# Attention with the even heads a phase ahead and the value projection beside the scores; routing of the mixture of experts from the first group on

## What was changed

In the attention the scores of one half of the heads are a step of their own. The even heads' scores of phase j+1 are made in the middle of phase j, the odd heads' at the start of phase j+1. The value projection is cut from 4 products of 512 columns for a phase into 32 of 64 columns, which alternate with the scores' products in the other 64 rows of TensorE. The weights are transposed in 16 pieces from 64 rows in place of 8 from 128 rows. Maxima, biases, exponentials and copies follow the new order, the sum of the weights moves into their own phase, and one cast goes from VectorE to ScalarE. In the mixture of experts the routing of the next chunk begins one group earlier, and the products of experts 2 and 3 of the first chunk stand ahead of the last transposes of the attention.

```diff
-            def scores(c, par, j, first=False):
+            def scores(c, j, h, values=None):
                 n = c * CHUNK_BLOCKS + j
...
-                if not first:
-                    pe.wait_ge(att2_e_ready, n)
+                after(pe, att2_e_ready, 2 * (n - 1) + (h + 1))
                 pe.sem_inc(pe_gate, 1)
+                at = slice(h * SEQ, (h + 1) * SEQ)
                 for half in range(2):
-                    for h in range(2):
-                        at = slice(h * SEQ, (h + 1) * SEQ)
-                        mm(score_heads[h][half * SEQ:(half + 1) * SEQ, :], ident_bf[at, at], mask_bf[at, :],
-                           start=True, stop=False, skip_group_check=True)
+                    mm(score_heads[h][half * SEQ:(half + 1) * SEQ, :], ident_bf[at, at], mask_bf[at, :],
+                       start=True, stop=False, skip_group_check=True)
                 for p in range(PAIRS):
                     for half in range(2):
-                        for h in range(2):
-                            at = slice(h * D, (h + 1) * D)
-                            toks = slice((2 * j + half) * SEQ, (2 * j + half + 1) * SEQ)
-                            ins = mm(score_heads[h][half * SEQ:(half + 1) * SEQ, p * SEQ:(p + 1) * SEQ],
-                                     qr[par][p][at, toks], kT2[par][at, toks],
-                                     start=False, stop=(p == PAIRS - 1), skip_group_check=True)
-                ins.then_inc(att2_s_done, 1)
+                        toks = slice((2 * j + half) * SEQ, (2 * j + half + 1) * SEQ)
+                        ins = mm(score_heads[h][half * SEQ:(half + 1) * SEQ, p * SEQ:(p + 1) * SEQ],
+                                 qr[par][p][at, toks], kT2[par][at, toks],
+                                 start=False, stop=(p == PAIRS - 1), skip_group_check=True)
+                    if p == PAIRS - 1:
+                        ins.then_inc(att2_s_done, 1)
+                    if values:
+                        value_part(*values, 1 - h, p)
+
+            def value_part(c, j, r, p):
+                at = slice(r * D, (r + 1) * D)
+                for h in range(2):
+                    ins = mm(values_ps[r][h * SEQ:(h + 1) * SEQ, p * D:(p + 1) * D],
+                             vT2[c % 2][at, (2 * j + r) * SEQ:(2 * j + r + 1) * SEQ], wo_w[at, h, p],
+                             start=(p == 0), stop=(p == PAIRS - 1), skip_group_check=True)
+                if p == PAIRS - 1:
+                    ins.then_inc(vw_done, 1)
...
             def weights_T(c, j, values_ps=values_ps, vw_read=1):
...
-                for half in range(2):
-                    if vw_read:
-                        pe.wait_ge(vw_ready, (n + 1) * 2 + half + 1)
-                    for p in range(half * 4, half * 4 + 4):
-                        ins = nc.tensor.transpose(values_ps[half][:, (p % 4) * P:(p % 4 + 1) * P],
-                                                  p_sc[:, j % 2, p * P:(p + 1) * P], ident[:])
-                    ins.then_inc(pT_done, 1)
+                if vw_read:
+                    pe.wait_ge(vw_ready, (n + 2) * 2)
+                pe.sem_inc(pe_gate, 1)
+                for p in range(PAIRS):
+                    for r in range(2):
+                        at = slice(r * SEQ, (r + 1) * SEQ)
+                        ins = nc.tensor.transpose(values_ps[r][:, p * SEQ:(p + 1) * SEQ],
+                                                  p_sc[at, j % 2, p * P:(p + 1) * P], ident[at, at])
...
             def phase(b, j, par, prev, front, more):      # TensorE
                 f = b + 1
-                scores(b, par, j, not prev and j == 0)
+                scores_values(b, j, 1, (b, j))
                 if j < 3 and front:
                     queries(f, 1 - par, 2 * j + 2)
+                    q_norms(f, 2 * j + 1)
...
-                value_proj(b, par, j, prev or j >= 2)
...
+                if j < 3 or front:
+                    scores_values(*lag(b, j, -1), 0, (b, j))
...
+                if prev or j >= 1:
+                    weights_T(*lag(b, j, 1))
                 if prev or j >= 2:
                     values_out(*lag(b, j, 2))
...
-                if prev or j >= 1:
-                    weights_T(*lag(b, j, 1))
...
             def phase(b, j):                              # GpSimd
-                exp_bias(b, b % 2, j)
+                exp_bias(b, j, 1)
...
+                if b + 1 < CHUNKS or j < 3:
+                    exp_bias(*lag(b, j, -1), 0)
...
-                if b > 0 or j >= 1:
-                    softmax_divide(*lag(b, j, 1))
...
+                softmax_divide(b, j)
...
             def first_group():                            # TensorE, mixture of experts
...
                 weights_of(0, 0, 0)
                 weights_of(0, 0, 1)
+                router(1, 1)
+                hidden_of(0, 0, 2)
+                hidden_of(0, 0, 3)
+                weights_of(0, 0, 2)
+                weights_of(0, 0, 3)
                 weights_T(CHUNKS - 1, 3, last_T_ps, 0)
-                router(1, 1)
                 values_out(CHUNKS - 1, 3)
...
             def gelu_step(c, par, back, front, more):     # VectorE
...
-                    if g == 0 and more:
-                        rows_sum(c + 2)
+                    if g == 0:
+                        if c == 1:
+                            out_var(CHUNKS - 1)
+                        if more:
+                            rows_sum(c + 2)
+                        if front:
+                            route_top(c + 1)
                     if g == 1:
...
-                        if front:
-                            route_top(c + 1)
-                    if g == 2 and front:
-                        route_weights(c + 1)
+                            route_weights(c + 1)
```

More of the change, by code:

```diff
@@ L386, in build @@
         gxT_ready = sem("gxT_ready")
+        gxT_high = sem("gxT_high")
         kn_done = sem("kn_done")
@@ L515, in lag @@
         def lag(b, j, back):
-            return (b, j - back) if j >= back else (b - 1, j - back + CHUNK_BLOCKS)
+            return divmod(b * CHUNK_BLOCKS + j - back, CHUNK_BLOCKS)
         def flat(ap):
@@ L810, in heads, with q_root @@
                 return p_sc[:, j % 2].rearrange("p (h s) -> p h s", s=SEQ)
-            def q_root(c, par, steps):
+            def q_root(c, par):
                 pool.wait_ge(q_rms_in, c + 1)
-                for step in steps:
+                for step in range(NEWTON_STEPS):
                     order(pool.tensor_tensor(q_root_t, q_root_y, q_root_y, ALU.mult))
@@ L881, in phase @@
             def phase(b, j):
-                if j == 3 and b + 1 < CHUNKS:
-                    q_root(b + 1, (b + 1) % 2, range(1))
-                exp_bias(b, b % 2, j)
+                exp_bias(b, j, 1)
                 if j == 0 and b > 1:
                     out_norm(b - 2)
+                if j == 2 and b > 0:
+                    out_rows(b - 1)
+                if j == 3 and b + 1 < CHUNKS:
+                    q_root(b + 1, (b + 1) % 2)
+                if b + 1 < CHUNKS or j < 3:
+                    exp_bias(*lag(b, j, -1), 0)
+                if j == 0 and b + 1 < CHUNKS:
+                    key_square(b + 1)
                 if j == 2 and b + 1 < CHUNKS:
                     key_finish(b + 1)
-                if j == 3 and b + 1 < CHUNKS:
-                    q_root(b + 1, (b + 1) % 2, range(1, NEWTON_STEPS))
                 if b == CHUNKS - 1:
@@ L894, in phase @@
                     if j == 3:
+                        gap_power(0)
+                        rows_scale(1)
                         weight_rest(0)
-                        rows_scale(1)
-                if b > 0 or j >= 1:
-                    softmax_divide(*lag(b, j, 1))
[L899 to L906, removed]
+                        weight_low(0)
+                softmax_divide(b, j)
             key_square(0)
@@ L910, in _ @@
             ln_root(ROT_NORMS)
-            q_root(0, 0, range(NEWTON_STEPS))
+            q_root(0, 0)
+            exp_bias(0, 0, 0)
             for b in range(CHUNKS):
@@ L915, in _ @@
             out_norm(CHUNKS - 2)
-            softmax_divide(CHUNKS - 1, CHUNK_BLOCKS - 1)
             def out_scale(b):
@@ L1268, in _ @@
             pe.wait_ge(moe_w_ready, 1)
-            def scores(c, par, j, first=False):
+            def scores(c, j, h, values=None):
                 n = c * CHUNK_BLOCKS + j
-                if j == 0:
+                par = c % 2
+                if j == 0 and h == 0:
                     pe.wait_ge(kT_ready, c + 1)
                     pe.wait_ge(q_sum_ready, (c + 1) * PAIRS)
-                if not first:
-                    pe.wait_ge(att2_e_ready, n)
+                after(pe, att2_e_ready, 2 * (n - 1) + (h + 1))
@@ L1308, in weights_T, with value_free, scores_values @@
+            def value_free(c, j, r):
+                n = c * CHUNK_BLOCKS + j
+                if j == 0 and r == 0:
+                    pe.wait_ge(vT_ready, c + 1)
```

(163 more changed lines are left out.)

44 lines of the change are left out of this document (13 added, 31 removed).

## What the kernel has to compute

```python
def _L1_attn_ref(x, wq, wkv, wo, q_norm_w, k_norm_w):   # 16 query heads, one key/value head, 64 tokens a sequence
    q = x @ wq.T
    kv = x @ wkv.T
    ...
    q = _rmsnorm(_rope(q), q_norm_w)
    k = _rmsnorm(_rope(k), k_norm_w)
    ...
    scores = jnp.einsum('bqgtd,bqgsd->bqgts', q, k) * scale
    scores = jnp.where(mask[None, None, None], scores, NEG)
    attn = jax.nn.softmax(scores, axis=-1)
    out = jnp.einsum('bqgts,bqgsd->bqgtd', attn, v)
    ...
    return out @ wo.T

def _L1_ffn_ref(x, gamma, beta, Wr, br, W1, b1, W2, b2):  # 8 experts, 2 for each token
    ...
    logits = jnp.einsum('bsd,de->bse', xn, Wr) + br
    top_vals, top_idx = jax.lax.top_k(logits, K)
    w = jax.nn.softmax(top_vals, axis=-1)
    w_full = jnp.einsum('bsk,bske->bse', w, jax.nn.one_hot(top_idx, E, dtype=w.dtype))
    for e in range(E):
        h = jax.nn.gelu(jnp.einsum('bsd,dh->bsh', xn, W1[e]) + b1[e], approximate=False)
        y_e = jnp.einsum('bsh,hd->bsd', h, W2[e]) + b2[e]
        y = y + y_e * w_full[..., e, None]
    return y
h = _layernorm(h + _L1_attn_ref(h, ...), axis=-1)
h = _layernorm(h + _L1_ffn_ref(h, ...), axis=-1)
```

## Where the time went without the edit

| what | value |
| --- | --- |
| time, median of 3 | 2233.86 us |
| the profiled execution's own time | 2234.25 us |
| its span | 2232.4 us |
| TensorE (PE) busy | 2109.0 us, 94% |
| VectorE (DVE) busy | 1494.5 us, 67% |
| ScalarE (ACT) busy | 1245.9 us, 56% |
| GpSimd (POOL) busy | 477.7 us, 21% |
| the chain that ended last | PE 70%, POOL 10%, issue 10%, DVE 6%, ACT 4% |

### One profiled run, no edit

One profiled execution on the slowest core, in us unless ns is written; L12 is line 12 of the kernel. 1 busy time (PEld: TensorE's weight loads), 2 busy tenths in 40 slices (PEclk: granted clock), 3 DMA queues, 4 the chain that ended last, 5 costly groups with the idle time before them and its releaser, 6 DMA issues.

```text
span 2232.4 us, 45743 instructions
## 1 busy us (share of the span) xinstructions
PE 2109.0 (94%) x17072; PEld 1593.9 (71%) x17072; DVE 1494.5 (67%) x2529; ACT 1245.9 (56%) x2695; POOL 477.7 (21%) x806
## 2 busy tenths in 40 slices
PE   6999999999999999999999999998899789997797
PEld 4777777787777777778777777775555566665565
DVE  4666676666666667666666666675666668786465
ACT  2555555555555555555555555554665278888665
POOL 3100000100000000010000001003776335555433
PEclk9999999999999999999999999999999789999799
DMA  3000000000000000000000000000000000000000
GB/s 104 4 2 3 4 2 3 2 4 3 2 4 2 4 4 2 3 2 4 3 2 4 2 3 4 1 1 1 1 2 1 1 2 2 2 3 2 2 9 14
DMA packets 58209, 12.17 MB, mean 5 GB/s; under 512 B 55183, under 2 KB 56911, under 8 KB 57807
## 3 DMA queue, kind: packets, MB, share of 16 engines
q1 hardware_dynamic: 58063, 10.15, 2.6%
HBM read 9.09 MB, written 1.05 MB: 5 GB/s over the span
## 4 chain that ended last, share of the span: by engine, by line
PE 70%; POOL 10%; issue 10%; DVE 6%; ACT 4%; SPq 0%; DMA 0%; POOLq 0%; DVEq 0%; ACTq 0%
PE bank L989 21%; PE bank L982 15%; PE bank L984 14%; PE bank L974 7%; PE bank L966 2%; POOL p_sc L839 2%; PE bank L1288 2%; POOL p_sc L751 1%; PE bank L1316 1%; DVE p_max L2390 1%; PE bank L1174 1%; ACT p_sc L1812 1%; DVE p_sum L2395 1%; POOL ln_rstd L733 1%; DVE bank L2418 1%
## 5 line engine op out<-in xcount | busy, mean ns | idle before, releaser
L2034 DVE SCALAR_TENSOR_TENSOR prod_bd<-bank,neg_b,abar 128x450 f32<-128x450 f32 x684 | 468.6, 685 | 441.3 <-PE bank L989 429.3
L1558 ACT ACTIVATE ah_sb<-bank 128x450 f32<-128x450 f32 x684 | 373.8, 546 | 632.3 <-PE bank L984 632.1
L989 PE MATMUL bank<-ah_sb,w_s 128*128 128x450 f32 x1368 | 628.8, 541 | 0.0
L982 PEld LDWEIGHTS bank<-mix,h_sb 128*128 128x128 f32 x2736 | 466.1, 189 | 192.7 <-issue 178.2
L982 PE MATMUL bank<-mix,h_sb 128*128 128x150 f32 x2736 | 581.2, 294 | 0.7 <-ACT h_sb L1554 0.7
L984 PE MATMUL bank<-mix,h_sb 97*128 97x150 f32 x2736 | 574.8, 291 | 0.0
L1554 ACT ACTIVATE h_sb<-bank 128x512 f32<-128x512 f32 (+1 forms) x684 | 406.4, 595 | 65.7 <-PE bank L974 39.4
L984 PEld LDWEIGHTS bank<-mix,h_sb 97*128 97x128 f32 x2736 | 436.5, 190 | 0.0
L974 PE MATMUL bank<-w_hl,y_hl 128*128 128x512 f32 (+1 forms) x684 | 423.8, 620 | 7.2 <-DVE y_hl L2026 7.2
L2043 DVE TENSOR_REDUCE sT<-prod_bd 128x900 f32 (+1 forms) x342 | 372.7, 1090 | 40.6 <-DVE prod_bd L2034 16.2
L599 POOL COPY pT<-p_sc 75x144 f32<-75x144 f32 x172 | 52.0, 330 | 1032.7 <-PE bank L966 1026.7
(11 more groups left out here) (373 smaller groups left out, 2513.2 us busy)
## 6 DMA issues: line engine op xcount, KB each, us to landing
p_sc<-in_x_dram SPq DMA_DIRECT2D x42, 56.2 KB, 2.0
p_sc<-in_x_dram SPq DMA_DIRECT2D x44, 28.1 KB, 2.4
lat_w<-in_lat_w_dram SPq DMA_DIRECT2D x1, 1024.0 KB, 5.1
vw<-in_q_w_dram SPq DMA_DIRECT2D x1, 1024.0 KB, 5.7
out_dram<-hN SPq DMA_DIRECT2D x8, 128.0 KB, 1.9
rows<-in_rows_dram SPq DMA_DIRECT2D x1, 516.0 KB, 3.6
pT<-in_w_blocks_dram SPq DMA_DIRECT2D x1, 512.0 KB
vw<-in_e_w_dram SPq DMA_DIRECT2D x1, 512.0 KB, 5.1
```

The lines of the kernel that those rows point to most:

```text
L982: nc.tensor.matmul(ah_ps[pair][:, at:at + 2 * V], h0_sb[:, k % 2, 0, chans], mix[:, 0], start=(q == 0), stop=False, skip_group_check=True)
L989: nc.tensor.matmul(z_ps[pair][:, 0:PAIR_V], w1_s[:], ah_sb[:, pair, :], start=True, stop=True).then_inc(z_done, 1)
L1558: nc.scalar.activation(ah_sb[:, pair, :], ah_ps[pair][:, 0:PAIR_V], ACT.Copy).then_inc(ah_ready, 1)
L2034: vec.scalar_tensor_tensor(prod[:, k % 2, pair].rearrange("p (j v) -> p j v", v=V), z_ps[pair][:, 0:PAIR_V].rearrange("p (j v) -> p j v", ...
```

## Measured

New time over old: 0.9863, so faster.

| kernel | median, us | lowest to highest, us | runs |
| --- | --- | --- | --- |
| before | 2234.07 | 2233.07 to 2235.92 | 4 |
| changed | 2203.68 | 2203.34 to 2203.76 | 4 |

The ratio is 0.9863 with an interval of 0.9846 to 0.9880. The profiled execution took 2203.76 us with a span of 2202.0 us.

A forecast was written before the change was run, and what follows sets the result against it. Steady attention was taken as bound by TensorE, nearly full, and a ring through GpSimd's division. Gains of 11 us there, 8 in the last chunk and 4 in the experts sum to 23 us: 2211 us, 2195 to 2226 for 8 in 10.

The forecast's parts named there:

- Steady attention: Stretch of some 250 us before 2050 us: less waiting for GpSimd's division, minus TensorE's added costs, net 11 us gained.
- the wait for the division: Steady attention: transposes wait for GpSimd 0.75 us a phase; most of it goes, 21 us at most over some 28 phases.
- 10 us of costs: Steady attention: TensorE gives some time back, including perhaps 6 us for masks, and ScalarE is close behind; net gain 11 us.
- the overlap of scores and exponentials: Attention: one half's exponentials run while the other half's scores are made; no separate size in the steady phases.
- Masks: Attention on TensorE: the masks' four products, made as two pairs, may cost about 0.2 us more a phase, 6 us in all.
- Transposes: Attention on TensorE: the weights' transposes, 1.03 us before, may get a little cheaper with two row groups; counted as nothing.
- Last chunk: End of the attention: overlapping scores and exponentials can save up to 12.5 us until ScalarE is full; 8 us taken.
- Mixture of experts: After the attention: an earlier router and two experts ahead take perhaps 4 us of about 12 us of TensorE idle time.
- The slow side: Attention: 64-row transposes and small value products don't overlap, costing 1.5 us a phase, 48 us, 2249 us; slower by over 0.2%: 0.07.

## Looking back

### Why the prediction was right

2211 us was forecast, 2203.7 us came, inside the range of 2195 to 2226. A phase below is the work on two sequences of 64 tokens; a chunk has four, the second attention 32.

The main cause: in the kernel before, two rings across the engines were about equally tight. The weights' transposes, ahead of the next scores, waited for GpSimd's division (0.75 us a phase), and the next scores waited for the exponentials of both halves of the heads. The change opens both, since it moves sum and division into the weights' own phase and frees one half's scores while the other half's exponentials run. A settled chunk of the attention, the usual one with its four phases at full clock, went from 37.17 to 34.30 us. With the division cut to a sixteenth in the kernel before it took 36.5 us, and the whole kernel got only 7 us faster (ratio 0.9968), as the scores then stood 0.65 us a phase for the exponentials. With nearly half of the exponentials cut as well a chunk took 33.9 us, the whole kernel got 41 us faster (0.9813), and TensorE was busy 49.9 of 50 us. With only the old 128-row transposes put back, the changed kernel's chunk took 35.33 us: of the 2.87 us that a chunk gained, the new order brings 1.84 and the cheaper transposes 1.03.

- **Steady attention, 11 us forecast, 23.0 us measured** (28 phases, 266.01 to 243.02 us): right in direction, and the term that was mis-sized. I took the wait for the division, 0.75 us a phase or 21 us at the most, as the whole gain and took 10 us of costs off it. That wait was the later of two that end within 0.3 us of each other (the exponentials ended at 1960.91 us, the scores started at 1961.17 us), and removed by itself it is worth 7 us in the whole kernel. I named the overlap of scores and exponentials, but gave it no share; it is what makes the rest of the gain possible.
- **Masks, 0.2 us a phase of added cost forecast:** masks, scores and values went from 2.29 to 2.52 us a phase. Held.
- **Transposes, counted as nothing:** they became 0.39 us a phase cheaper (1.03 to 0.64 us), more than the masks cost. Alone in the kernel before they left the time as it was (ratio 1.0006, 0.9990 to 1.0022), since the scores behind them wait for exponentials. In the new order they are worth 0.26 us a phase, 5.5 us over the attention by the traces; the medians, 2201.55 us without them and 2203.68 us with them, don't show it, as the two traces differ by 6.1 us in code ahead of the attention that is the same in both.
- **Why not more:** both engines are nearly full. Of a chunk's 34.30 us ScalarE is busy 33.42 and TensorE 33.09. With both rings cut and less work for ScalarE, TensorE alone would hold 8.5 us a phase, against 8.6 in the changed kernel.
- **Last chunk, 8 us forecast, 7.8 us measured** from its first to its last exponentials (39.75 to 31.99 us). ScalarE's idle time there went from 9.0 to 2.4 us, in the direction forecast: the waits of 2.4 to 2.8 us a phase before the first half's exponentials are gone.
- **Mixture of experts, 4 us forecast, not found.** From the last exponentials to the end the changed kernel takes 1.0 us more. Counted from the last transposes it takes 3.9 us less, of which 2.5 us is work that was only moved ahead of them. TensorE's waits of 8.5 us for the next chunk's rows went and a step takes 15.06 us for 15.42 us, but 8.4 us of waits for the activations of ScalarE and one of 2.6 us for the last transposed weights came in their place. This part was read from the two traces and not undone by itself.
- **The sum is partly luck.** 23 us were forecast and 30 came: the steady term was 12 us too small and the experts' term promised 4 us that did not come, and the two errors partly cancel.
- **The slow side** was that the small products and the 64-row transposes don't overlap, at 1.5 us a phase and 48 us. With the value products behind the scores instead of alternating, and nothing else changed, the products' part of it was measured: 1.54 us of TensorE's time and 1.41 us of the phase, 2252.34 us, 48.7 us above the changed kernel and slower than before. Splitting the heads pays only because the values fill the other 64 rows.

That the products of one half alone are slow is also what the Trainium skill would say: its page "TensorE: Matmul & The Clock Gate" (The mechanism) states that a weight load overlaps running products only when it goes to another group of rows. The traces agree: 2.03 us a half with all scores' products first, 1.26 us when they alternate with products in the other rows. The same page (LDWEIGHTS) states that a load costs by its columns and not by its rows; a load of 64 rows took 139 ns on the median and one of 128 rows 141 ns, and 16 of the former took 0.57 us together and 8 of the latter 0.86 us, so the smaller ones overlapped.

Shown by runs: the worth of the division's wait alone, of the transposes alone in the kernel before, of alternating, and that both rings together held the kernel before. Shown by one trace each: the worth of the transposes in the new order, and the split between steady phases, last chunk and experts. Open: what the exponentials' ring is worth without the division's, since it was not cut alone.

### What to carry to other kernels

A row that says "engine X waited 13.5 us for Y" is an upper bound for what Y is worth: look at what the next instruction behind the wait also needs, and when that was ready. Here it was ready 0.3 us earlier, so removing the first wait gave 7 us, a third of the 21 us that 28 phases of it add up to, while removing both gave 41 us. Before you say that an edit costs nothing, compare the stretch that it touches: two totals that agree within 2 us hid 5.5 us here, behind 6.1 us in code that neither touched. When a matmul of 64 rows is split off, put independent work of the other 64 rows between its products, instruction by instruction; behind them it costs full price.

### What the runs showed that I had not expected

- A wait put back on one half's exponentials cost 119 us, since in the new order it closes a ring through half a phase of TensorE's work: 14.25 us from even scores to even scores in the phase shown, and a granted clock of 0.75 to 0.83 for 0.99. In this kernel the order made for early release is 88 us worse than the old one when the release comes late.
- A cheaper instruction group, 38% less time in 32 phases, changed nothing in the kernel before. At full clock a phase was 0.12 us shorter, but five intervals at a granted clock of 0.84, for three, took that back. In the new order the same group gave 0.26 us a phase.
- The kernel before ran from 2227.18 to 2236.10 us over 19 runs, a spread of 0.4%, so the 7 us of the cut division needed ten runs to stand clear.
